# Local and rotated context attention of layer 1 in one pipeline of 16 groups, with LayerNorm reading x in place

## The diff under test

`attention` now takes a dictionary of kinds. Cross0 is called with one kind, as before; local and cross1 are called together: one block, 16 groups, 64 batches, in which groups 0 to 7 are local and 8 to 15 rotated, and each stage asks for the kind of its group. Counters of what only one kind does are kept per kind (`of_kind`, `past`). The rotation's products go to buffers of the local part (`tc` is `cm`, `ts` is one of `far`), `ybo` is `on`, and `pad` is `keep`. The masks of cross1 are set by VectorE at group 4 (`late_masks`) and not at the start of a block. In all attentions LayerNorm reads x in place (the copy is gone), and q and k share one buffer `r2` for the second difference. The diff leaves out stages whose edit is only a kind test or the new name of a counter.

```diff
@@ -135,9 +135,9 @@
-    def __init__(self, nc, sc, x_sb, ident, bank):
+    def __init__(self, nc, sc, x_sb, ident, bank, still=False):
         self.nc, self.x, self.ident, self.bank = nc, x_sb, ident, bank
-        self.xg = sc.sb("ln_x", [128, GB, D], F32)
+        self.xg = None if still else sc.sb("ln_x", [128, GB, D], F32)
         self.st = sc.sb("ln_st", [128, GB, 6], F32)
         self.mv = sc.sb("ln_mv", [128, GB, 2], F32)
         self.ve = sc.sb("ln_ve", [128, GB], F32)
@@ -160,12 +160,16 @@
         need(dve, self.applied, GB * g)
         nc.vector.tensor_copy(self.xg[:], self.x[:, bass.ds(g * GB, GB), :]).then_inc(self.copied, 1)
-    def stats(self, dve, g):
+    def source(self, b, first):
+        return self.xg[:, b, :] if first is None else self.x[:, first + b, :]
+    def stats(self, dve, g, first=None):
         nc = self.nc
-        dve.wait_ge(self.copied, g + 1)
+        if first is None:
+            dve.wait_ge(self.copied, g + 1)
         need(dve, self.var, GB * g)
         for b in range(GB):
-            nc.vector.bn_stats(self.st[:, b, :], self.xg[:, b, :]).then_inc(self.stat, 1)
+            nc.vector.bn_stats(self.st[:, b, :], self.source(b, first)).then_inc(self.stat, 1)
         dve.wait_ge(self.stat, GB * (g + 1))
         need(dve, self.rstd_done, g)
         hold(dve, self.held)
@@ -182,12 +186,12 @@
         pool.wait_ge(self.eps_added, g + 1)
         nc.gpsimd.tensor_tensor(self.rs[:], self.ve[:], self.power[:], ALU.pow).then_inc(self.rstd_done, 1)
-    def apply(self, dve, g):
+    def apply(self, dve, g, first=None):
         nc = self.nc
         dve.wait_ge(self.rstd_done, g + 1)
         need(dve, self.turned, g)
         for b in range(GB):
-            nc.vector.tensor_scalar(self.xh[:, b, :], self.xg[:, b, :], self.mv[:, b, 0:1], self.rs[:, b:b + 1],
+            nc.vector.tensor_scalar(self.xh[:, b, :], self.source(b, first), self.mv[:, b, 0:1], self.rs[:, b:b + 1],
                                     ALU.subtract, ALU.mult).then_inc(self.applied, 1)
     def turn(self, pe, g):
@@ -533,12 +537,12 @@
                 pipeline(pool, HP, [(PR, outputs), (SC, value_clip), (SM, divide), (TU, weights), (1, ln_rstd)])
-def unrolled(stages):
+def unrolled(stages, batches):
     lags = max(lag for lag, _ in stages)
-    for n in range(B + lags):
+    for n in range(batches + lags):
         for lag, stage in stages:
-            if 0 <= n - lag < B:
+            if 0 <= n - lag < batches:
                 stage(n - lag)
...
@@ -550,20 +554,31 @@
     return at
-def attention(nc, ios, common, kind, w, loaded):
+def attention(nc, ios, common, ws, loaded):
+    kinds = list(ws)
     x_sb, ident, ident_b = common["x"], common["ident"], common["ident_b"]
     scr_q, scr_k, scr_m = common["scr_q"], common["scr_k"], common["scr_m"]
-    cross, rope, masked = kind != "local", kind == "cross1", kind != "cross0"
-    rows = XROWS if cross else KROWS
+    GROUPS, BATCHES = NG * len(kinds), B * len(kinds)
+    FIRST = {k: NG * i for i, k in enumerate(kinds)}
+    def kind(g):
+        return kinds[g // NG]
+    def crossed(g):
+        return kind(g) != "local"
+    def roped(g):
+        return kind(g) == "cross1"
+    def at_x(g):
+        return g % NG * GB
...
@@ -573,13 +588,13 @@
         mt_ps = sn_ps[0][:, 0, 0:S // 2].bitcast(BF16)
         ot_ps = m_ps[:, 0:H * OW].rearrange("p (c n) -> p c n", c=2)
         or_ps, y_ps = m_ps[:, 2 * S:3 * S], m_ps[:, 3 * S:3 * S + D]
-        ln = LayerNorm(nc, sc, x_sb, ident, u_ps)
+        ln = LayerNorm(nc, sc, x_sb, ident, u_ps, still=True)
         xT = sc.sb("xT", [128, GT], F32)
-        cT = [sc.sb(f"cT{i}", [128, GT], F32) for i in range(2)] if cross else None
+        cT = [sc.sb(f"cT{i}", [128, GT], F32) for i in range(2)]
         full = {x: sc.sb(f"full_{x}", [128, GT], F32) for x in "qk"}
         r1 = {x: sc.sb(f"r1_{x}", [128, GT], F32) for x in "qk"}
-        r2 = {x: sc.sb(f"r2_{x}", [128, GT], F32) for x in "qk"}
+        r2 = sc.sb("r2", [128, GT], F32)
         parts = {x: sc.sb(f"parts_{x}", [128, PARTS, GT], BF16) for x in "qk"}
         qT = [sc.sb(f"qT{i}", [XROWS, H, GT], BF16) for i in range(2)]
         kT = [sc.sb(f"kT{i}", [XROWS, H, GT], BF16) for i in range(2)]
@@ -594,18 +609,7 @@
         den = sc.sb("den", [128, H], F32)
         oh = sc.sb("oh", [128, D], F32)
         oT = sc.sb("oT", [128, S], F32)
-        if rope:
-            tc, ts = sc.sb("tc", [128, GT], F32), sc.sb("ts", [128, GT], F32)
-            ybo = sc.sb("ybo", [128, D], F32)
-            keep = sc.sb("keep", [128, B], F32)
-            pad = sc.sb("pad", [128, B], F32)
-        if kind == "cross0":
-            lens = sc.sb("lens", [128, B], F32)
-        if cross:
-            own = sc.sb("own", [B, S], F32)
-            drop = sc.sb("drop", [B, S], F32)
-            mrow = sc.sb("mrow", [B, PARTS, S], BF16)
-        if kind == "local":
+        if "local" in kinds:
             ck = sc.sb("ck", [128, GB], F32)
             ckh = sc.sb("ckh", [128, GB, H], F32)
             cm = sc.sb("cm", [128, GT], F32)
@@ -614,16 +618,47 @@
             gate = sc.sb("gate", [128, GB * H], F32)
             far = [sc.sb(f"far{i}", [128, GT], F32) for i in range(VB)]
             on = sc.sb("on", [128, D], F32)
+        if "cross1" in kinds:
+            tc, ts = cm, far[(NG - 3) % VB]
+            ybo = on
+            keep = sc.sb("keep", [128, B], F32)
+            own = drop = sc.sb("own", [B, S], F32)
+            pad = keep
+        if "cross0" in kinds:
+            lens = sc.sb("lens", [128, B], F32)
+            own, drop = sc.sb("own", [B, S], F32), sc.sb("drop", [B, S], F32)
+        mrow = sc.sb("mrow", [B, PARTS, S], BF16)
         s = Signals(sc)
         XT, QM, KM, VM, FA, SN, ST, AV, OR = 2, 3, 4, 5, 6, 10, 11, 12, 13
-        released = {x: s["taken_" + x] for x in "qk"}
-        complete = {x: s["sum_" + x] if rope else s["taken_" + x] for x in "qk"}
+        def of_kind(name, g):
+            return s[f"{name}_{kind(g)}"]
+        def past(eng, name, g):
+            if g >= 0:
+                eng.wait_ge(of_kind(name, g), g % NG + 1)
+        def past_batch(eng, name, t):
+            if t >= 0:
+                eng.wait_ge(of_kind(name, t // GB), t % B + 1)
+        def complete(eng, x, g):
+            past(eng, ("sum_" if roped(g) else "taken_") + x, g)
         landed = [s["rows_in0"], s["rows_in1"]]
-        n_reads = 3 * PARTS - 1 + (1 if cross else 0)
-        preset = 1 + VB if rope else 3 + VB
+        def reads(g):
+            return sum(16 * (3 * PARTS - 1 + (1 if crossed(i) else 0)) for i in range(g % 2, g + 1, 2))
+        preset = 3 + VB
+        mask_kind = [k for k in kinds if k != "local"][0]
+        mask_group = max(FIRST[mask_kind] - 4, 0)
         def head_values(a):
             return a.rearrange("p j n w -> p (j n) w")
...
@@ -647,67 +682,72 @@
                                          scr[g % 2, first:first + count].rearrange("i (e h) t -> (i e) (h t)", h=H))\
                                 .then_inc(landed[g % 2], 16)
-                if cross:
+                if crossed(0):
                     load_ctx(0)
-                    for p in range(2):
-                        sp.dma_start(qT[p][KROWS:XROWS, :, :].rearrange("p h t -> p (h t)"), ios.ones)\
-                            .then_inc(s["ones_in"], 16)
+                for p in range(2):
+                    sp.dma_start(qT[p][KROWS:XROWS, :, :].rearrange("p h t -> p (h t)"), ios.ones)\
+                        .then_inc(s["ones_in"], 16)
                 ios.start(sp)
-                if cross:
-                    sp.wait_ge(s["mask_set"], 1)
-                    sp.dma_start(scr_m.rearrange("i (b t) -> b i t", t=S), mrow[:]).then_inc(s["mask_out"], 16)
-                    sp.wait_ge(s["mask_out"], 16)
-                for g in range(NG):
-                    if cross and g + 1 < NG:
+                for g in range(GROUPS):
+                    if g == mask_group:
+                        sp.wait_ge(s["mask_set"], 1)
+                        sp.dma_start(scr_m.rearrange("i (b t) -> b i t", t=S), mrow[:]).then_inc(s["mask_out"], 16)
+                        sp.wait_ge(s["mask_out"], 16)
+                    if g + 1 < GROUPS and crossed(g + 1):
                         load_ctx(g + 1)
                     if g >= 2:
-                        sp.wait_ge(landed[g % 2], 16 * n_reads * (g // 2))
+                        sp.wait_ge(landed[g % 2], reads(g - 2))
                     sp.wait_ge(s["lo_q"], g + 1)
                     sp.dma_start(scr_q[g % 2].rearrange("i p t -> p i t"), parts["q"][:]).then_inc(s["written_q"], 16)
                     rows_of("q", g, scr_q, qT)
                     sp.wait_ge(s["lo_k"], g + 1)
                     sp.dma_start(scr_k[g % 2].rearrange("i p t -> p i t"), parts["k"][:]).then_inc(s["written_k"], 16)
                     rows_of("k", g, scr_k, kT)
-                    if cross:
+                    if crossed(g):
```

(168 more changed lines are left out.)

100 lines of the change are left out of this document (49 added, 51 removed).

## What the kernel has to compute

```python
# local, layer 1
attn = softmax(where(triu(64, k=1), -65000, q @ k.T * SCALE))     # in each chunk of 64
out_local = attn @ v
cross = sigmoid((q . cum_k) * SCALE)                              # cum: sums of chunk means before this chunk
out = out_local + cross[..., None] * cum_v * 0.5
x = x + out.reshape(B, N, C) @ W_out
# rotated context attention, layer 1
q, k, v = rope(ln(x) @ Wq.T), rope(ctx @ Wk.T), ctx @ Wv.T        # 16 heads of 8
attn = softmax(masked(q @ k.T * HD ** -0.5))                      # causal, and attention_mask
x = x + (attn @ v) @ Wo.T + bo
```

## Where the time went without the edit

| what | value |
|---|---|
| median of 3 runs | 2075.98 us |
| the profiled execution | 2074.02 us, span 2072.2 us |
| TensorE busy | 1797.3 us (87%) |
| VectorE busy | 1117.7 us (54%) |
| ScalarE busy | 1075.3 us (52%) |
| GpSimd busy | 646.0 us (31%) |
| mean granted TensorE clock | 0.935 |
| TensorE busy in 1450 to 1550 us (end of local) | 97.85 us, granted clock 1.00 |
| TensorE busy in 1550 to 1600 us | 25.25 us, granted clock 0.70 |
| TensorE busy in 1600 to 1700 us (rotated) | 79.34 us, granted clock 0.86 |

### One profiled run, no edit

The page is one execution under the profiler, slowest core; times in us unless marked ns, Lnnn a source line. Parts: engine busy times, 40 slices in busy tenths (PEclk is TensorE's granted clock), DMA queues, the critical chain, the costliest instruction groups (busy, mean ns, idle before and its releaser), DMA issues. The chain is left out here.

```text
span 2072.2 us, 46774 instructions
## 1 busy us (share of the span) xinstructions
PE 1797.3 (87%) x16918; PEld 1371.9 (66%) x16918; DVE 1117.7 (54%) x3110; ACT 1075.3 (52%) x2831; POOL 646.0 (31%) x789
## 2 busy tenths in 40 slices
PE   5999999999389988999999996799994699998177
PEld 3677777776277775777777774578772476776177
DVE  4788888877467652222222223466554567665134
ACT  4999999999155553333333332355541344443022
POOL 2666666666422200000000002323313323211545
PEclk9999999999689999999999998799996799997589
DMA  6000000000355520000000002444321443423131
...
DMA packets 50197, 115.31 MB, mean 56 GB/s; under 512 B 8232, under 2 KB 41042, under 8 KB 45918
## 3 DMA queue, kind: packets, MB, share of 16 engines
...
## 5 line engine op out<-in xcount | busy, mean ns | idle before, releaser
L1217 ACT ACTIVATE top_hT<-top_h_ps,L_ffn_b_sb 128x512 f32<-128x512 f32 x256 | 173.6, 687 | 223.6 <-PE top_h_ps L1155 223.1
L1164 PEld LDWEIGHTS top_y_ps<-down_sb,top_hT 128*128 128x128 f32 x2048 | 238.6, 192 | 30.1 <-issue 29.9
L847 ACT ACTIVATE cross_eT<-cross_st_ps 128x512 f32<-128x512 f32 x256 | 153.8, 602 | 192.8 <-PE cross_st_ps L759 191.3
L936 DVE TENSOR_REDUCE cross_nm<-cross_sn_ps 128x4 f32<-128x512 f32 x256 | 171.3, 685 | 131.4 <-PE cross_sn_ps L738 131.0
L1164 PE MATMUL top_y_ps<-down_sb,top_hT 128*128 128x128 f32 x2048 | 238.8, 275 | 0.0
L1155 PE MATMUL top_h_ps<-top_xT,up_sb 128*128 128x512 f32 x512 | 232.4, 597 | 0.0
L1326 DVE SCALAR_TENSOR_TENSOR top_acc<-top_y_ps,top_wt,top_acc 128x128 f32<-128x128 f32 x224 | 63.0, 344 | 310.5 <-PE top_y_ps L1164 310.5
L511 POOL TENSOR_TENSOR a_tw<-a_ex,a_rec 128x512 f32<-128x512 f32 x128 | 142.5, 1134 | 128.6 <-DVE a_rec L458 128.6
L422 DVE SCALAR_TENSOR_TENSOR a_qkv_i<-a_sg,a_qkv_ps 128x512 int32<-128x512 bf16 x192 | 125.0, 678 | 82.7 <-ACT a_sg L352 82.7
L1155 PEld LDWEIGHTS top_h_ps<-top_xT,up_sb 128*128 128x128 f32 x512 | 93.1, 192 | 93.5 <-issue 93.2
L376 ACT ACTIVATE a_ex<-a_dc 128x128 f32<-128x128 f32 x512 | 150.0, 297 | 1.3 <-DVE a_dc L446 1.1
...
## 6 DMA issues: line engine op xcount, KB each, us to landing
...
```

The costliest lines, as they stand in the source:

```text
L847: nc.scalar.activation(eT[t % 2][:, 4 * c:4 * c + 4, :], st_ps[c % 2][:], ACT.Exp, scale=scale)\
L936: nc.vector.tensor_reduce(nm[:, 4 * c:4 * c + 4], sn_ps[c % 2][:], AX.X, ALU.max, negate=True)\
L1164: m = nc.tensor.matmul(y_ps[e % 2][:, b, :], hT[e % 2][:, c, b * S:(b + 1) * S], w["down"][:, e, c, :], start=(c == 0), stop=(c == FC - 1))
L1217: h = nc.scalar.activation(hT[e % 2][:, c, :], h_ps[c][:], ACT.Relu, bias=w["up_bias"][:, e, c:c + 1])
```

## Measured

New time over old: 0.9731, so faster.

The kernel after takes 2021.88 us (median of 4 runs, 2019.53 to 2026.57) against 2075.56 us before (4 runs); the ratio is 0.9731, 95% interval 0.9708 to 0.9754. That is 54 us less. The forecast was 2029 us, in the range 2014 to 2044.

What follows compares the result with a forecast made beforehand. TensorE was taken to bound the attention steps, so only the seam could gain: 46 us there plus 7 at the rotated start, less 4 for masks and 2 for stalls, makes 47 us, from 2076 to 2029 us, range 2014 to 2044.

Steps and rivals of the forecast that it cites:

- TensorE is the limit in the steps of attention: Late in the local block TensorE is busy 9.67 of 10 us, VectorE 5.74; only the seam between blocks can gain.
- the local tail (10): End of local work, about 10 us, that stays out of the 66.1 us before the first rotated score.
- the projections of two groups (10): Turns and projections of two groups, put at 10 us at full clock, that stay out of the 66.1 us.
- 46 us go there: Between the last full local step and the first rotated score, 46 us of 66.1 us vanish.
- 7 more at the slow start of the rotated scores: From 1620 to 1630 us TensorE is busy 6.17 us at clock 0.50; a better start gives another 7 us.
- TensorE runs slow in the seam: From 1550 to 1600 us TensorE is busy 25.25 us at mean granted clock 0.70; the change can gain there.
- Mask work of 8 us, of which 4 show: VectorE's mask work, 8 us by estimate, now sits amid local steps, where some 4 us of it show.
- 2 us of stalls for shared buffers in the mixed steps: Steps around the change from local to rotated may stall 2 us for shared buffers.
- Sum: 53 - 6 = 47 us: Whole kernel: 53 us go, 6 us come back, so 47 us less, from 2076 to 2029 us.
- The copies of LayerNorm and the shared second difference: LN copies that fall away are VectorE time off the path; the shared second difference costs nothing.
- The way to slower: In mixed steps rotation waits; 16 groups cost 4 us each, 64 us against 47, near 2093 us; slower 0.01.

## Afterwards

### Why the prediction was right, and which term was mis-sized

The main cause of the gain is overlap. LayerNorm, projections, splitting and the DRAM round trip of the first rotated groups, which ran alone between two blocks, run under local scores. With the two kinds in one block but 13 empty steps between them, so that nothing overlaps, the kernel took 2070.93 us; without the empty steps it takes 2021.88. That is 49 of the 54 us. The other 5 us (1.5 to 8) are what the end and start of a block cost by themselves, since the kernel without overlap stands that far below the 2075.26 us of two blocks. Overlap gives back idle time above all: over both attentions TensorE was idle 62.1 us before and 21.8 after. With it goes the low clock of the idle stretch, which was worth about 7.5 us when it was lifted in the two-block kernel.

- *TensorE is the limit in the steps of attention, so that only the seam can give time.* Right. The stretch from the last local residual to the first rotated one went from 80.2 to 8.8 us, while the 32 rotated batches behind it took 243.8 us against 244.5.
- *Of the 66 us from the last full local step to the first rotated score, the local tail (10) and the projections of two groups (10) stay; 46 us go there, and 7 more at the slow start of the rotated scores.* Right in kind, and on the low side. In the traces the 66.1 us became 0.4, and the local steps ahead of them grew by 10.1 us (216.1 to 226.2 from the first local residual), with all waits for masks and maxima in it. From the first rotated score to the last rotated residual it took 273.6 us before and 273.5 after, so the local tail and the better start cancel, where the prediction had a loss of 10 against a gain of 7. Net that is 66.1 - 0.4 - 10.1 + 0.1 = 55.7 us.
- *TensorE runs slow in the seam, and that comes back too.* Right in kind. Over both attentions its busy time fell by 15.7 us for the same instructions, and the clock rose from 0.94 to 1.00. But these 15.7 us were not all in the path. With useless products that kept the clock of the seam at 0.93 in place of 0.63, the two-block kernel gained 7.5 us (4.6 to 10.2); a clock of 1.00, and a local block that did not end 1.4 us later for the added products, might have given somewhat more. A slow product in a chain of waits costs its own added time only where the next step waits for it; most of the seam is waits for normalised rows and for rows from DRAM.
- *Mask work of 8 us, of which 4 show.* This is the mis-sized term. The prediction counted eight small operations behind the first cast, where six follow, and sized them by the first cast in the seam, 2.04 us; all seven took 6.0 us there. In the middle of local the same seven took 2.0 us, and TensorE waited 0.46 + 0.41 us behind them. So at most 0.9 us showed in place of 4. That half of the work shows does fit these 2.0 us, but by luck, since it does not hold at the size for which it was said: with 5.7 us more of such work in the same place, 7.7 us in one piece, TensorE waited 6.18 us and the time was 5.6 us higher. Work of 8 us would have cost 6 us or more, by estimate from that kernel, and not 4.
- *2 us of stalls for shared buffers in the mixed steps.* The size is met, the cause is not. The rotated q products run in the mixed steps with no wait for a buffer. But up to the first rotated score TensorE waits 0.78 + 0.21 + 0.79 + 0.21 = 2.0 us for VectorE's maxima and their parts. Such waits stand in the rotated groups of the kernel before too (0.79 us at 1658.02), and in none of its last local steps.
- *Sum: 53 - 6 = 47 us.* Measured were 54 us in the medians and 55 over the two attentions in one trace each. By these traces and in the prediction's terms, projections, masks and stalls were to add 10 + 4 + 2 = 16 us to the local steps and added 10.1: 3 us less for the masks, and 3 less because the projections fill idle time (before, TensorE waits 0.33 us for ScalarE in each of the last seven local steps; after, it does not). The tail less the better start was to take 3 us and took nothing.
- *The copies of LayerNorm and the shared second difference cost and give nothing.* Right: alone in the two-block kernel they gave 2074.11 us, ratio 0.9996 (0.9983 to 1.0008), though VectorE loses 24 instructions.
- *The way to slower: rotation waits for buffers or masks, and each of 16 groups costs 4 us more.* It did not come: TensorE is busy 478.20 of 500 us over both attentions.

Why the masks were slow at the seam is seen in GpSimd's timeline there, kernel before:

```profile
1570.87 5.47 POOL L1066 MEMSET cross_vp<- 128x2048 f32 x3
...
1593.02 1.26 POOL L1027 TENSOR_TENSOR cross_full_k<-cross_tc,cross_ts 128x512 f32<-128x512 f32 x1
1594.24 1.15 POOL L1035 TENSOR_TENSOR cross_r_q<-cross_r_q,cross_parts_q 128x512 f32<-128x512 f32 x1
```

GpSimd's three memsets run from 1570.87 to 1576.3, under VectorE's mask operations, which start at 1570.72, go in steps of about 1.8 us and end at 1576.70. In the two kernels with useless products the first cast took 0.29 us and later ones more, and the sum stayed at 5.9 us, beside memsets of 5.62 us. In group 4 of the merged kernel no memset runs, and the next two operations take 0.24 and 0.16 us in place of 1.78 and 1.67. The first cast takes 1.03 us there in place of 2.04; a GpSimd subtraction runs from 1368.58 to 1369.74 beside it, and the cast ends at 1369.81. The Trainium skill, page "SBUF — State Buffer", section "SBUF: two separate sides", says that the port pair shared by VectorE and GpSimd is "an **exclusive lock**, not a bandwidth split": a VectorE instruction in a 2-port mode and a GpSimd instruction keep each other out for a whole instruction. The durations of 1.8 us, one memset each, agree; that the mask operations run in such a mode is not shown, and no run here took the memsets away alone. Nor does every GpSimd instruction have this effect: the power on 128x4 values from 1370.09 to 1371.11 lies over the three row products of the merged kernel, which take 0.48 us together.
